# Graph attention layer on one core: late loads in pieces, one adjacency scan a step, the one-hot on ScalarE, and a new order around the last items

### What does this kernel compute?

```python
def _L0_gnn_ref(h, adj, Wq, bq, ..., ln2_b):        # h 2048x256 f32, adj 2048x2048 int32, 0.2% ones
    mask = adj.astype(jnp.float32) + jnp.eye(n, dtype=jnp.float32)
    q = (h @ Wq.T + bq).reshape(n, N_HEADS, D_K)     # 8 heads of 32; k and v alike
    ...
    scores = jnp.einsum('nhd,mhd->hnm', q, k) / jnp.sqrt(jnp.float32(D_K))
    scores = jnp.where(mask[None, :, :] == 0, jnp.float32(-1000000000.0), scores)
    attn = jax.nn.softmax(scores, axis=-1)
    ctx = jnp.einsum('hnm,mhd->nhd', attn, v).reshape(n, D_MODEL)
    attn_out = ctx @ Wo.T + bo
    h1 = _layer_norm(h + attn_out, ln1_g, ln1_b)
    ff = jax.nn.relu(h1 @ W1.T + b1) @ W2.T + b2     # hidden 1024
    h2 = _layer_norm(h1 + ff, ln2_g, ln2_b)
    return h2
```

### What was edited?

- K and V weights come in two transfers, and TensorE runs ten 128x128 matmuls on ones while it waits for them.
- Adjacency tiles 5, 6 and 7 and both feed-forward weights are loaded in pieces, where a piece is issued only when the one two before it has landed; tile 5 now waits for the table. The other tiles' loads are issued one a step, after the load of the tile's own row.
- The row sums of x come as a 257th column of the Q product (a column of -1/256 in the weights) in place of 32 extra products; the bias is added last.
- BEHIND: one scan and one check a step (0 to 7), and two (tiles 14, 15) in step 8.
- The one-hot of places is made on ScalarE by squares of a difference and one ReLU, a step later than the product on VectorE was.
- The long scan comes one step later; GpSimd keeps the roots to step 11 in place of 8.
- The product of the bias of the second layer with the first layer's weights (`fold_b2`) moves from TensorE's step 0 to step 1.
- Item LONG: its exponential goes ahead of tile 15's ReLUs, tile 15's second layer is cut in three (blocks 0-3, 4-5, 6-7) around the long rows' sum and projection, and its row sums on ScalarE come after the long rows' normalization.

```diff
-POOL_ROOTS = 8
+POOL_ROOTS = 11
+WARM = 10
 ITEMS = T + 1
-BEHIND = {0: (6,), 1: (7, 8), 2: (9, 10), 3: (11,), 4: (12,), 5: (13,), 6: (14,), 7: (15,)}
+BEHIND = {0: (6,), 1: (7,), 2: (8,), 3: (9,), 4: (10,), 5: (11,), 6: (12,), 7: (13,), 8: (14, 15)}
 SCANNED_BY = 8
+AHEAD = 8
...
-            def load_adj(t):
+            for k in range(KD):
+                sp.dma_start(wkvq[:, k, 0:2 * D], rows[:, k, 0:2 * D]).then_inc(kv_weights_in[k], 16)
+
+            def load_adj(t, paced=False):
                 r = t % ADJ_RING
                 if t >= ADJ_RING:
                     sp.wait_ge(scanned, t - ADJ_RING + 1)
                     sp.wait_ge(checked, t - ADJ_RING + 1)
                 for c in range(PIECES):
                     cols = bass.ts(c, N // PIECES)
-                    sp.dma_start(adj_ring[:, r, cols], adj[bass.ts(t, P), cols]).then_inc(adj_in[r], 16)
+                    if paced and c >= 2:
+                        sp.wait_ge(adj_in[r][c % 2], 16 * (PIECES // 2 * (t // ADJ_RING) + c // 2))
+                    sp.dma_start(adj_ring[:, r, cols], adj[bass.ts(t, P), cols]).then_inc(adj_in[r][c % 2], 16)
...
             sp.dma_start(bias_blocks[:], bias_row[:, 3 * D:5 * D].rearrange("o (a p) -> (o a) p", p=P)).then_inc(wo_in, 16)
-            sp.dma_start(b1[:], b_1).then_inc(ff_weights_in, 16)
-            load_adj(5)
+            sp.dma_start(b1[:], b_1).then_inc(w1_in[0], 16)
             for r in range(TABLE_PARTS):
                 sp.wait_ge(table_written[r], 16 * T // TABLE_PARTS)
-            load_adj(EARLY)
-            sp.wait_ge(gathered[0], 16 * (NBRS - FIRST))
-            sp.dma_start(w1[:], w_1.rearrange("(k p) n -> p k n", p=P)).then_inc(ff_weights_in, 16)
-            sp.dma_start(w2[:], w_2.rearrange("(k p) n -> p k n", p=P)).then_inc(ff_weights_in, 16)
+            load_adj(5, paced=True)
+            load_adj(6, paced=True)
+            for c in range(4):
+                if c >= 2:
+                    sp.wait_ge(w1_in[c % 2], 16 * (c // 2 + 1 - c % 2))
+                sp.dma_start(w1[:, c // 2, bass.ts(c % 2, FF // 2)],
+                             w_1.rearrange("(k p) n -> p k n", p=P)[:, c // 2, bass.ts(c % 2, FF // 2)]).then_inc(w1_in[c % 2], 16)
+            load_adj(7, paced=True)
+            for c in range(4):
+                if c >= 2:
+                    sp.wait_ge(w2_in[c % 2], 16 * (c // 2))
+                sp.dma_start(w2[:, bass.ts(c, FB // 4)],
+                             w_2.rearrange("(k p) n -> p k n", p=P)[:, bass.ts(c, FB // 4)]).then_inc(w2_in[c % 2], 16)
             for r in range(2):
-                sp.dma_start(ln2[:, r], ln_rows[2 + r:3 + r, :].to_broadcast([P, D])).then_inc(ff_weights_in, 16)
-            for t in range(EARLY + 1, EARLY + ADJ_RING):
-                load_adj(t)
+                sp.dma_start(ln2[:, r], ln_rows[2 + r:3 + r, :].to_broadcast([P, D])).then_inc(w2_in[r], 16)
             for j in range(ITEMS + 3):
-                for t in BEHIND.get(j, ()):
-                    if t + ADJ_RING < T:
-                        load_adj(t + ADJ_RING)
                 if GATH_RING + j < T:
                     load_self(GATH_RING + j)
+                if AHEAD + j < T:
+                    load_adj(AHEAD + j)
                 if 0 <= j - 3 < ITEMS:
                     store_out(j - 3)
...
+            g.memset(wkvq[:, :, 3 * D], -1.0 / D).then_inc(pool_consts, 1)
...
-                if j == LONG - 5:
+                if j == LONG - 4:
                     long_own()
-                elif j == LONG - 4:
-                    long_first(range(4))
                 elif j == LONG - 3:
-                    long_first(range(4, 8))
+                    long_first(range(SLOTS))
                 elif j == LONG - 2:
                     long_rest()
...
+            pe.wait_ge(ones_ready, 1)
+            for n in range(WARM):
+                mm(bank[WO_BANK][:, 0:P], ones[:], ones[:], start=True, stop=True)
             for t in range(T):
...
-                bias(b, 0, True)
                 for k in range(KD):
-                    last = mm(b, xt[:, t, k], wkvq[:, k, 2 * D:3 * D], start=False, stop=k == KD - 1, skip_group_check=True)
-                last.then_inc(q_product, 1)
+                    mm(b, xt[:, t, k], wkvq[:, k, 2 * D:3 * D + 1], start=k == 0, stop=False, skip_group_check=True)
+                mm(b[:, 0:D], ones_bf[0:96, :], bias_parts[:, 0:D], start=False, stop=True, skip_group_check=True).then_inc(q_product, 1)
...
+            def second_layer(p, first=0, end=FB):
                 dst = bank[FF2_BANK + p % 2][:, 0:D]
-                if p >= 2:
-                    pe.wait_ge(half2, p - 1)
-                add_turned(dst, h1_t)
-                for f in range(FB):
+                if first == 0:
+                    if p >= 2:
+                        pe.wait_ge(half2, p - 1)
+                    add_turned(dst, h1_t)
+                for f in range(first, end):
                     if f % 2 == 0:
                         pe.wait_ge(relu_done, 4 * p + f // 2 + 1)
                     last = mm(dst, hid[:, f], w2[:, f], start=False, stop=f == FB - 1, skip_group_check=True)
-                last.then_inc(ff2_done, 1)
...
-            for t in range(T):
-                if t % (T // 2) == 0:
-                    pe.wait_ge(x_biased, 1 + t // (T // 2))
-                last = add_row_sum(bank[TURN_BANK + 2][:, t:t + 1], xt[:, t], True)
-            last.then_inc(x_summed, 1)
+            pe.wait_ge(bias_cols_ready, 1)
+            for k in range(KD):
+                last = mm(bank[FF1_BANK][:, 0:1], ones[:], bo_cols[:, k:k + 1], start=k == 0, stop=k == KD - 1)
+            last.then_inc(bo_summed, 1)
             pe.wait_ge(q_done, T)
             for p in range(ITEMS + 1):
                 if p < ITEMS:
@@ -697,11 +716,17 @@
                 if p == LONG:
                     for a in range(4):
                         first_layer(p - 1, a)
-                    second_layer(p - 1)
+                    second_layer(p - 1, 0, 4)
                     sum_slots(p)
+                    second_layer(p - 1, 4, 6)
                     project(p)
+                    second_layer(p - 1, 6, FB)
                     turn_norm(p)
                     continue
+                if p == 1:
+                    pe.wait_ge(w1_in[0], 48)
+                    pe.wait_ge(w1_in[1], 32)
+                    fold_b2()
...
+            af(bo_mean[:], bank[FF1_BANK][:, 0:1], ACT.Copy, scale=-1.0 / D).then_inc(bo_mean_ready, 1)
+            act.wait_ge(bo_mean_ready, 1)
+            act.wait_ge(q_done, T)
+            af(x_mean[:], q[:, :, D], ACT.Identity, bias=bo_mean[:, 0:1]).then_inc(x_mean_ready, 1)
...
+            def mark_places():
+                act.wait_ge(place_coded, 1)
+                act.wait_ge(checked, T)
+                for t in range(T):
+                    last = af(place_sq[:, t], col_no[:, 0:P], ACT.Square, bias=place_code[:, t:t + 1])
+                last.then_inc(place_squares, 1)
+                act.wait_ge(place_squares, 1)
+                af(onehot, place_sq, ACT.Relu, bias=ones[:, 0:1], scale=-1.0).then_inc(onehot_ready, 1)
...
+                if j == SCANNED_BY + 2:
+                    mark_places()
             h1_copy(LONG - 1)
             spread_2(LONG - 2)
+            exponent(LONG)
             for a in range(4):
                 relu(LONG - 1, a)
-            exponent(LONG)
-            spread_2(LONG - 1)
...
+            def code_places():
                 dve.wait_ge(places_copied, 1)
-                dve.wait_ge(long_step, 2)
-                v.scalar_tensor_tensor(out=place_code[:], in0=places[:], scalar=float(N), in1=minus_marks[:],
-                                       op0=ALU.subtract, op1=ALU.mult).then_inc(long_step, 1)
-                dve.wait_ge(long_step, 7)
-                dve.wait_ge(checked, LONG)
-                v.tensor_tensor(onehot, col_no[:, 0:P].unsqueeze(1).to_broadcast([P, T, P]),
-                                place_code[:].unsqueeze(2).to_broadcast([P, T, P]), ALU.is_equal).then_inc(onehot_ready, 1)
+                v.scalar_tensor_tensor(out=place_code[:], in0=places[:], scalar=float(N), in1=marks[:],
+                                       op0=ALU.subtract, op1=ALU.mult).then_inc(place_coded, 1)
...
                     fold_b1()
+                elif j == 2:
                     masks(1, EARLY, EARLY + 3)
                 elif j == SCANNED_BY:
                     mark_long()
                     masks(2, EARLY + 3, T)
                 elif j == SCANNED_BY + 1:
-                    mark_places()
-                elif j == LONG - 4:
+                    code_places()
+                elif j == LONG - 3:
                     scan_long()
```

More of the change, by code:

```diff
@@ L67, in sem @@
             return ctx.enter_context(nc.semaphore(name))
-        wkvq = sb("wkvq", [P, KD, 3 * D])
+        wkvq = sb("wkvq", [P, KD, 3 * D + 1])
         wo = sb("wo", [P, KD, D + 1])
@@ L96, in build @@
```

(98 more changed lines are left out.)

### What did one profiled run look like?

The page is one execution under the profiler, slowest core; times in us unless marked ns, Lnnn a source line. Parts: engine busy times, 40 slices in busy tenths (PEclk is TensorE's granted clock), DMA queues, the critical chain, the costliest instruction groups (busy, mean ns, idle before and its releaser), DMA issues.

```text
span 292.7 us, 4776 instructions
## 1 busy us (share of the span) xinstructions
PE 256.4 (88%) x1548; PEld 220.8 (75%) x1548; DVE 226.4 (77%) x318; ACT 163.1 (56%) x474; POOL 151.0 (52%) x170
## 2 busy tenths in 40 slices
PE   1999999999598998988989999999679999958680
PEld 1444478999397897977979998999669999947570
DVE  0796927849899999999999999998999969380301
ACT  1052536631579788769676747756277577531341
POOL 6400027777675866766767766777777710000001
PEclk9999999755589999999999999999999999997686
DMA  7999965799998972543634634656555110000100
GB/s 230 342 399 407 370 236 194 254 361 375 384 355 294 315 222 74 159 129 88 175 108 119 182 92 121 173 172 216 162 137 150 43 32 20 1 0 20 37 2 16
DMA packets 31192, 52.45 MB, mean 179 GB/s; under 512 B 6905, under 2 KB 12797, under 8 KB 31051
## 3 DMA queue, kind: packets, MB, share of 16 engines
q1 hardware_dynamic: 17960, 27.54, 28.1%
q0 software_dynamic: 10480, 19.86, 22.7%
q10 hardware_dynamic: 2726, 4.73, 4.3%
HBM read 60.70 MB, written 6.42 MB: 229 GB/s over the span
## 4 chain that ended last, share of the span: by engine, by line
DVE 41%; PE 23%; issue 14%; DMA 11%; SPq 6%; ACT 3%; POOL 1%; POOLq 0%; DVEq 0%
PE psum L635 9%; DVE idx L1072 9%; DMA adj_ring<-in_adj_dram 9%; DVE sc L1154 8%; DVE prod L1143 8%; PE psum L648 6%; PE psum L617 5%; SPq L353 4%; DVE pv L1199 3%; PE psum L625 2%; DVE half L1208 1%; DVE outs L1234 1%; DVE gath L1065 1%; DMA gath<-kv_table,idx 1%; DVE psum L1190 1%
## 5 line engine op out<-in xcount | busy, mean ns | idle before, releaser
L457 POOL DMA_INDIRECT gath<-kv_table,idx x112 | 115.8, 1034 | 70.6 <-issue 55.5
L635 PE MATMUL psum<-h_t,w 128*128 128x128 f32 x544 | 70.1, 283 | 1.6 <-ACT h_t L935 1.6
L635 PEld LDWEIGHTS psum<-h_t,w 128*128 128x128 f32 x544 | 67.7, 199 | 3.0 <-ACT h_t L935 1.6
L648 PE MATMUL psum<-w,hid 128*128 128x256 f32 x272 | 61.8, 380 | 3.7 <-ACT hid L867 3.6
L648 PEld LDWEIGHTS psum<-w,hid 128*128 128x128 f32 x272 | 50.3, 190 | 10.4 <-ACT hid L867 4.2
L617 PE MATMUL psum<-eye,pv 128*128 128x128 f32 x288 | 39.0, 295 | 10.2 <-DVE pv L1199 10.2
L617 PEld LDWEIGHTS psum<-eye,pv 128*128 128x128 f32 x288 | 35.9, 154 | 12.7 <-issue 12.7
L867 ACT ACTIVATE hid<-psum,b_fold 128x128 f32<-128x128 f32 x136 | 38.7, 368 | 11.5 <-PE psum L635 11.1
L825 ACT ACTIVATE squares<-adj_ring,minus_half 128x2048 f16<-128x2048 int32 x16 | 32.0, 1997 | 23.1 <-DVE gath L1065 17.7
L1154 DVE TENSOR_REDUCE sc<-prod 128x64 f32<-128x2048 f32 x17 | 38.9, 2286 | 0.6
L1199 DVE TENSOR_TENSOR pv<-gath,psum 128x2048 f32<-128x2048 f32 x16 | 36.6, 2287 | 1.5
(11 more groups left out here) (142 smaller groups left out, 296.2 us busy)
## 6 DMA issues: line engine op xcount, KB each, us to landing
adj_ring<-in_adj_dram SPq DMA_DIRECT2D x64, 256.0 KB, 9.3
kv_table<-gath ACTq DMA_DIRECT2D x16, 256.0 KB, 5.6
gath<-kv_table SPq DMA_DIRECT2D x13, 256.0 KB, 3.0
w<-in_w_dram SPq DMA_DIRECT2D x2, 1024.0 KB, 7.2
out_dram<-outs SPq DMA_DIRECT2D x16, 128.0 KB, 2.9
gath<-kv_table,idx POOLq DMA_INDIRECT x112, 3.6
xt<-in_x_t_dram SPq DMA_DIRECT2D x3, 512.0 KB, 9.7
wkvq<-in_w_kvq_dram SPq DMA_DIRECT2D x1, 512.0 KB, 4.8
```

The source lines that it names most:

```text
L457: pool.indirect_dma_start(dst, None, table, bass.IndirectOffsetOnAxis(ap=ids, axis=0), bounds_check=N - 1, oob_is_err=False).then_inc(done ...
L635: last = mm(bank[FF1_BANK + f // HALF_FB][:, bass.ts(f % HALF_FB, P)], w1[:, k, bass.ts(f, P)], h1_t[:, k], start=f % HALF_FB == 0 and k = ...
L648: last = mm(dst, hid[:, f], w2[:, f], start=False, stop=f == FB - 1, skip_group_check=True)
```

### How long did it take before?

| | us |
|---|---|
| median of 3 runs | 295.61 (293.75 to 296.31) |
| the profiled execution | 294.42, span 292.7 |
| TensorE matmul busy | 256.4 (88%) |
| VectorE busy | 226.4 (77%) |
| ScalarE busy | 163.1 (56%) |
| GpSimd busy | 151.0 (52%) |
| chain that ended last | VectorE 41%, TensorE 23%, issue 14%, DMA 11%, SyncE's queue 6% |

### Faster or slower?

| | before | changed |
|---|---|---|
| median, us | 294.68 (4 runs, 293.38 to 296.31) | 303.21 (4 runs, 302.54 to 304.36) |
| span of the profiled execution | 292.7 | 302.5 |
| matmul / VectorE / ScalarE busy | 256.4 / 226.4 / 163.1 | 252.8 / 223.5 / 168.5 |

The account below looks back on a forecast made before the run. VectorE was taken to set the time from the first attention item to about item 9, TensorE afterwards. Gains of 5 + 3.8 + 1 + 1 us took 295.6 to about 285; predicted 285.5 us, range 280.5 to 292.

Parts of the forecast that it names:

- The start: First items, up to item 3: shorter gather wait and one scan a step put the kernel about 8.5 us ahead.
- about 3 us of the gather wait back: Start of the items: of VectorE's 4.24 us wait for item 1's gathered rows, loads in small pieces return about 3.
- Takes out a scan and its wait (3.2 us) in step 1 and another 2.3 us in step 2: VectorE's steps 1 and 2: one scan a step in place of two saves 3.2 us, then 2.3 us.
- Step 8: VectorE gets two moved scans in place of none, costing 4.6 us and leaving 3.9 us of lead at item 9.
- The one-hot on ScalarE: After item 9: a 7 us ScalarE block makes TensorE wait for its copies, charged at 3 to 5 us.
- paid back: At the long scan: 2 to 3 us of TensorE's charged wait returns because VectorE gets ahead of that scan.
- 2.29 us more from VectorE: The one-hot leaves VectorE, which gives 2.29 us; the forecast then put the lead at about 6 us.
- a lead of 5 us: Near item 15, after the one-hot's gains and charges: the changed kernel is 5 us ahead.
- The tail: Long rows at the end: their exponential, moved ahead of the ReLUs, gives about 3.8 us.
- 1 us of clock: Last first layer: FF2 work in the gaps may keep TensorE's clock up; 1 us of 2.8 counted.
- The table stage: At the start: warmed TensorE and a lighter table stage give 1 us, since loads pace that stage.
- The way named for the other side: Several steps: ScalarE block and too slowly paced loads stall TensorE, clock at half, 299 us; slower overall given 0.05.

### Why was the prediction wrong?

The forecast was 285.5 us (280.5 to 292), 3% faster; measured were 303.2, 2.9% slower than 294.7. The main cause is two stalls that the change makes by where it puts work in the order of an engine. With the product of the second bias and the first weights (`fold_b2`) back in step 0 alone the kernel took 298.4 us (four runs, 294.6 to 301.1), with the one-hot of places back on VectorE alone 297.9, and with both 294.2, the time of before.

1. **The start: "by item 3 the kernel is about 8.5 us ahead."** It was 4.1 us behind, and this term failed most, by 12.6 us. The forecast listed the fold's move from step 0 to step 1 among the changes and gave it no price. It is 6.8 us of TensorE at half clock. Before, it ran ahead of item 0's projection and held up ScalarE's exponential of item 1 until 76.0 us, but VectorE had two scans to do until 76.5 us, so it cost nothing. The change put it behind item 0's normalization, whose root stands behind 25 gathers on GpSimd: TensorE stood idle for 8.4 us, then did the fold, and VectorE waited 9.0 us for it. Nor would leaving it in step 0 have been free: with one scan gone, VectorE waited 4.4 us there, so the forecast's gain from the scan and the fold's price hang together.
2. **The same term, "about 3 us of the gather wait back".** The wait did fall, from 4.24 to 1.57 us, but item 1 started only 0.6 us earlier (65.07 against 65.66): VectorE came later, as item 0's weighted values started at 61.2 in place of 59.1, behind tile 5's scan, which had waited 3.4 us for a load that is now issued only behind the table. A shorter wait is no gain when the waiting engine arrives later.
3. **"Takes out a scan and its wait (3.2 us) in step 1 and another 2.3 us in step 2."** At most 2.7 us of this can be seen. With the one-hot back and the fold placed between item 0's projection and its normalization, where it cost no wait, item 2 started at 77.3 against 79.96 before and item 3 at 90.7 against 92.9, and the kernel took 292.0 us. In the next step the scan of tile 8 waited 2.3 us for its load. The changed kernel also moves less here: 266 GB/s from 60 to 70 us and 298 from 70 to 85 us, where the kernel before had 364 and 376.
4. **Step 8, "4.6 us" for its two scans.** Right, a little small: with the scans back in their old steps the stretch from item 3 to item 9 was 5.2 us shorter, and the two scans with a wait of 0.8 us for tile 15's load make 5.3. As the gain of point 1 wasn't there, this was a plain loss.
5. **The one-hot on ScalarE, "I charge 3 to 5 us, and count 2 to 3 of it as paid back", with 2.29 us more from VectorE.** The block was sized well (6.8 us for 7), the stall too (3.6 us). Two things failed. TensorE's clock fell to half behind the stall and the next matmuls took 2.7 us longer, the time from 197.1 to 202.6 us for work that takes 2.8 us at full clock. And nothing was paid back at the long scan, which still opened a gap: the slot sums of items 13 and 14 stood 15.9 us apart, where a step without it takes 10.3 (before, 15.1 between items 12 and 13), since ScalarE in its order waited 5.4 us for item 14's products. The 2.29 us taken from VectorE bought nothing there: with the one-hot back on VectorE that gap was the same 15.9 us, and the kernel was 5.3 us faster. Near item 15, where the forecast had a lead of 5 us, the kernel was 16.5 us behind. The Trainium skill ("ScalarE: Activation LUTs", What ACT_TABLE_LOAD costs) gives about 280 ns plus 0.833 ns a column for an activation with a pointer as bias and an overlap of about 93 ns; worked out from that page, an estimate, 16 squares of 128 columns take 4.7 us, and the trace has 4.77.
6. **The tail, 3.8 us for the earlier exponential of the long rows and 1 us of clock.** Right in mechanism: VectorE's wait for that exponential fell from 5.4 to 1.6 us. With the old order put back the kernel took 309.0 us, 5.8 more; in its trace 3.9 us come in ahead of the long sum and 2.5 behind it, where 1 was forecast and the granted clock was lower with the old order (0.72 against 1.00 around the long sum).
7. **The table stage, "1 us".** It isn't in the trace: the K and V products ended at 37.8 us against 36.1 before, and the first gather from the table started at 41.7 us against 41.5.

The way named for the other side (a ScalarE block and slow loads with the clock at half, 299 us) had half of the cause, the one-hot, and missed the fold. What is left open is how much the pacing by itself costs or gives, and what the ten warming matmuls, the sums of x as a column, the later long scan and the roots kept longer on GpSimd do alone; no run had only those.

### What carries over to other kernels?

Price every move in the diff, small ones above all: ask of each piece of work on an in-order engine what stands ahead of it, what that waits for, and who waits for the piece. What hides a piece can be work on another engine, and taking that work out lays the piece bare. Here VectorE waited 9.0 us for 6.8 us of matmuls behind a normalization, 4.4 us with them ahead of a projection, and not at all with them between the two, nor ahead of the projection as long as VectorE had two scans to do. Moving 2.3 us of work off VectorE as one block of 6.8 us on ScalarE, for which TensorE waits in every step, cost more than it freed, and a stall of TensorE can cost its length and then the clock.

### What did the runs show of the hardware?

- After TensorE stood idle for 3.56 us at full granted clock, the clock was 0.50 (1.2 GHz) for some 6 us though it worked throughout; 8 matmuls took 2.07 us in place of 1.06. In the kernel before, 3.61 us idle at full granted clock left it at 1.00, and the 16 matmuls behind took 3.72 us, as they do in other steps (3.62).
- The same 32 one-column matmuls of the fold took 6.83 us at a granted clock of 0.50, and 5.39 and 3.71 us in two other kernels in which the clock around them was partly up (0.74 and 0.62 from 65 to 70 us, 0.60 and 0.72 from 70 to 75 us).
- With late loads of 256 KB pieces, two of them out at a time, beside the gathers, the core moved 266 GB/s from 60 to 70 us and 298 from 70 to 85 us; with pieces of the same size issued without such waits it moved 364 and 376. The kernels differ in more than the pacing. A scan moved up to step 1, whose load stood behind the paced ones in the queue's order, waited 11.3 us for it.
- One indirect gather took GpSimd 1.00 us and 0.30 us to the next, so the root behind 25 of them started only at 75.3 us, though ScalarE had delivered its input at 69.6 us.
